# Two orders moved in the first attention: GpSimd's mask, split and latent subtraction, and VectorE's latent maxima

**Profile.** The page is one execution under the profiler, slowest core; times in us unless marked ns, Lnnn a source line. Parts: engine busy times, 40 slices in busy tenths (PEclk is TensorE's granted clock), DMA queues, the critical chain, the costliest instruction groups (busy, mean ns, idle before and its releaser), DMA issues. The chain is left out here.

```text
span 300.3 us, 7157 instructions; the slowest of 8 cores (297.0 to 300.3 us)
## 1 busy us (share of the span) xinstructions
PE 251.1 (84%) x2831; PEld 184.6 (61%) x2831; DVE 203.7 (68%) x485; ACT 177.3 (59%) x334; POOL 170.9 (57%) x156
## 2 busy tenths in 40 slices
PE   6899873999788755877978877979899999999982
PEld 2355552666335243656756654759798787999981
DVE  5466382427677763889996899755966984668553
ACT  3458924355323374888974796765837568666660
POOL 2244069970000089999999849586702754656662
PEclk9799997799999996999995999999999999999998
DMA  5999842017000000000000001556300000000000
GB/s 146 256 174 172 215 146 72 2 25 118 0 0 2 0 1 3 0 2 0 3 2 0 2 2 54 169 179 173 134 2 3 0 2 3 2 0 3 20 0 19
DMA packets 7489, 15.84 MB, mean 53 GB/s; under 512 B 2048, under 2 KB 4256, under 8 KB 7200
## 3 DMA queue, kind: packets, MB, share of 16 engines
q1 hardware_dynamic: 6320, 10.95, 12.4%
q0 software_dynamic: 432, 3.93, 8.1%
q10 hardware_dynamic: 704, 0.50, 0.7%
HBM read 19.05 MB, written 0.26 MB: 64 GB/s over the span
## 5 line engine op out<-in xcount | busy, mean ns | idle before, releaser
L783 PE MATMUL ps<-region 64*128 64x256 bf16 (+7 forms) x524 | 55.3, 268 | 9.9 <-DVE mxw L1627 5.8
L496 POOL TENSOR_TENSOR region<-stage,region 128x512 bf16<-128x512 f32 x32 | 37.2, 1165 | 36.2 <-ACT region L759 36.0
L783 PE MATMUL ps<-masks_b,ident_b 128*128 128x128 bf16 (+2 forms) x258 | 46.9, 289 | 5.1 <-DVE mv L1354 2.6
L783 PE MATMUL ps<-xh,gu_b 128*128 128x256 bf16 x384 | 48.1, 273 | 0.8 <-DVE stage L1831 0.6
L783 PEld LDWEIGHTS ps<-region 64*128 64x128 bf16 (+3 forms) x524 | 30.4, 98 | 23.7 <-DVE mxw L1627 8.0
L783 PEld LDWEIGHTS ps<-xh,gu_b 128*128 128x128 bf16 x384 | 35.9, 98 | 5.9 <-DVE stage L1831 2.4
L1831 DVE TENSOR_TENSOR stage<-region,ps 128x256 f32<-128x256 f32 x64 | 26.4, 418 | 19.5 <-ACT region L765 18.6
L783 PEld LDWEIGHTS ps<-masks_b,ident_b 128*128 128x128 bf16 x258 | 20.2, 100 | 25.5 <-issue 11.3
L765 ACT ACTIVATE region<-ps 128x256 f32<-128x256 f32 x64 | 24.2, 385 | 16.6 <-PE ps L783 16.2
L1428 DVE TENSOR_REDUCE mxb<-ps 128x2 bf16<-128x512 f32 (+1 forms) x28 | 18.3, 686 | 17.2 <-PE ps L783 16.9
L1627 DVE TENSOR_REDUCE mxw<-ps 128x2 bf16<-128x512 f32 (+3 forms) x32 | 25.7, 825 | 5.3 <-PE ps L783 5.1
(11 more groups left out here) (221 smaller groups left out, 505.5 us busy)
## 6 DMA issues: line engine op xcount, KB each, us to landing
gu_b<-in_gu POOLq DMA_DIRECT2D x1, 2048.0 KB, 23.7
first_w<-in_gu SPq DMA_DIRECT2D x4, 512.0 KB, 3.6
stage<-in_gu SPq DMA_DIRECT2D x4, 512.0 KB, 3.9
stage<-in_wqkv SPq DMA_DIRECT2D x2, 512.0 KB, 14.3
first_w<-in_down SPq DMA_DIRECT2D x2, 512.0 KB, 4.1
stage<-in_down SPq DMA_DIRECT2D x2, 512.0 KB, 3.8
down_b<-in_down POOLq DMA_DIRECT2D x1, 1024.0 KB, 9.4
wqkv_b<-in_wqkv POOLq DMA_DIRECT2D x1, 768.0 KB, 11.6
```

Source lines behind the costliest of these rows:

```text
L496: pool.tensor_tensor(h1[:, m % 4, 1, :], h1f[:, m % 4, :], h1[:, m % 4, 0, :], ALU.subtract)\
L783: return pe.matmul(o, l, r, start=start, stop=stop, skip_group_check=True)
```

**Old kernel.**

| what | before |
|---|---|
| median of 3 runs | 303.28 us (302.39 to 303.91) |
| profiled execution, its own time | 302.14 us |
| its span on the slowest core | 300.3 us (cores 297.0 to 300.3) |
| TensorE busy | 251.1 us (84%) |
| VectorE busy | 203.7 us (68%) |
| ScalarE busy | 177.3 us (59%) |
| GpSimd busy | 170.9 us (57%) |

**Computes.**

```python
# 16 heads of 8, window of 128 keys, S = 512
scores = where(allowed, einsum(q, k) * scale, NEG); local = softmax(scores) @ v
# latent branch: 64 pooled tokens, 4 heads of 8
lscores = einsum('bhsd,bhld->bhsl', rq, rk) * lscale
lscores = where(lat_allowed, lscores, NEG)
lattn = softmax(lscores)                      # minus the maximum, exp, over the sum
remote = (lattn @ rv) @ rout_w + rout_b
gate = sigmoid(local @ gl_w + remote_h @ gr_w)
mixed = gate * local + (1 - gate) * remote_h
```

**Change tried.** On GpSimd the keys of group 3 are masked before the first split, not after the subtraction, and the subtraction of the latent maxima comes before the third split, not after it. On VectorE `latent_in` comes ahead of the three row maxima of head 4, and the latent maxima come in step 5, behind its two row maxima. No instruction is added or left out.

```diff
@@ gpsimd
             mask_keys(1)
             mask_keys(2)
-            for k in range(QKV_CHUNKS):
-                split_chunk(k)
+            mask_keys(3)
+            split_chunk(0)
+            split_chunk(1)
             pool.wait_ge(lmx_ready, 1)
             pool.tensor_tensor(lpf, lpf, lat_bc(lmx), ALU.subtract).then_inc(ls_ready, 1)
-            mask_keys(3)
+            split_chunk(2)
             pool.wait_ge(lsum_ready, 1)
@@ vector
             for h in range(H):
+                if h == LS_AT + 1:
+                    latent_in()
                 for n in units0_beside(h):
                     max0(n)
-                if h == LS_AT + 1:
-                    latent_in()
+                if h == LS_AT + 2:
                     latent_maxima()
                 if h == GAM_AT + 1:
                     thresholds()
```

**Estimate beforehand.** No engine was short of time; a chain through GpSimd, ScalarE and TensorE set the pace. The 4.3 us alone gave 299.0 us, both terms 297.0 us; taking most of the second, it predicted 297.5 us, range 295.8 to 300.0 us.

**Outcome.** Faster: a run takes 1.4% less time than it did.

The changed kernel took 299.65 us (median of 4 runs, 299.26 to 299.84) against 303.6 us for the kernel before in the same rounds, which is the median of four runs with one of 317.06 us among them; the other three have a median of 303.28 us. Without that run the ratio is 0.9861, with a 95% interval of 0.9828 to 0.9893: faster by 1.4%, or 4.2 us, where the medians 303.28 and 299.65 us are 3.6 us apart. The forecast was 297.5 us with a range to 300.0 us. The direction and the range held, and the middle was 2 us too low. The profiled execution took 299.84 us, with a span of 298.0 us on its slowest core.

A forecast was written before the change was run, and what follows sets the result against it.

The forecast's parts named there:

- The first term: Chain to the latent exponential: subtraction ends at 43.9 instead of 48.2 us, exponential, copy and TensorE follow, 4.3 us gained.
- That the gain reaches the end: After the chain: nothing later waits for a transfer keeping its own time, so 4.3 us alone gives 299.0 us.
- The second term: TensorE behind its idle gap: with the gap cut to about 2 us the clock may hold, up to 2 us more.
- The masked keys: GpSimd, before the first split: the last masked keys fill time spent waiting for the first chunk, so they push nothing.
- The way to end slower: VectorE and GpSimd hold each other up, low clock enters second attention: about 305.5 us; chance 0.03 slower by over 0.5%.

**Why the prediction was right in direction and range, and 2 us too low.**

**The cause of the gain.** Before, GpSimd waited for the third weight chunk and split it (2.13 us) ahead of subtracting the latent maxima, which had been ready since 41.75 us. ScalarE's latent exponential waited for the subtraction, the copy of the first four heads' values stood behind that, and TensorE idled for the copy. The main cause of the gain is that the third split and the wait for its chunk left this chain. Moving that split alone gave 298.19 us against 303.01 us, ratio 0.9856, no less than the whole change (0.9861). The changed kernel with that split put back gave 302.61 us, ratio 0.9987, no gain. By the medians the split's move alone gained 4.8 us, and 5.4 us in a repeat (302.77 to 297.41 us, undisturbed runs), where the whole change gained 3.6 and 3.9 us; so the other two moves brought nothing, and may have cost about 1 us.

**The first term, 4.3 us for the shorter chain: right in its mechanism, and 0.5 to 1.3 us too large over all cores.** It was read from core 3, where the subtraction was to start at about 42 us and TensorE's turn (the transposes of the first four heads' values) 4.3 us earlier. Core 3 gave 42.18 us and 50.57 - 46.44 = 4.1 us. The mean of the eight cores gave 3.0 us in the first profile of the changed kernel, since the first chunk landed 0.8 us later than before. In a second profile of the changed kernel it landed as before, and the mean was 50.04 - 46.20 = 3.8 us. That the gain reaches the end held too: at the next transposes, those of the latent probabilities, the changed kernel was 55.90 - 52.36 = 3.5 us ahead in the mean, and 3.9 us (52.00) in the second profile, and the medians of the time gained 3.6 and 3.9 us.

**The second term, up to 2 us for the clock, of which the forecast took 1.5 us: this step failed, because the gap stayed longer than it said.** The forecast had said that TensorE's gap ahead of the turn shrinks to about 2 us, and that the clock may then hold. The price was right. With TensorE kept busy by dummy matmuls, the stretch from the turn to the latent transposes fell from 5.86 to 3.67 us in the kernel before, and the time by 2.0 us (303.01 to 300.46 us, 2.6 us, by the medians). But the changed kernel got little of that: the stretch took 5.32 us in its first profile and 5.80 us in the second, a gain of 0.5 and 0.1 us. In the first profile the clock held on cores 3 and 7, with gaps of 1.80 and 1.40 us and 3.68 us for the stretch. On the other six the gap was 2.71 to 5.35 us and the stretch took 5.20 to 6.55 us. In the second all eight gaps were 2.72 to 4.14 us and the clock fell on every core.

That it may hold at about 2 us is borne out. With gaps of 1.29 to 2.00 us (these two cores, and all 16 of the two profiles with the split's move alone) it was 1.00 through the whole stretch on 13 of 18 cores. With gaps of 2.71 to 8.35 us it was so on none of 30, and its mean over the stretch was 0.54 to 0.72.

The granted clock of such a fall is seen in the kernel before on core 3: after a gap of 4.54 us it was 0.50 from 52 to 56 us, the 1.2 GHz level, and 0.96 in the next 4 us. The same stretches of the changed kernel on this core, at 1.00 (columns: window, its length, and for PE, PEld, DVE, ACT and POOL the busy us and instructions, then the clock, DMA share and GB/s):

```profile
48.00:52.00 4.00, 4.00 (x55) 2.91 (x54) 2.02 (x4) 1.88 (x3) 3.99 (x3) 1.00 0.23 89
52.00:56.00 4.00, 4.00 (x50) 2.63 (x49) 2.06 (x4) 2.34 (x4) 3.76 (x3) 1.00 0.01 2
```

The Trainium skill, "TensorE: Matmul & The Clock Gate", Part 1, says that "the default state is throttled, and activity releases the throttle"; the 0.50 behind the gap of before and the 1.00 of every kernel whose gap was filled agree.

**Why the gap stayed long.** The forecast gave its 2 us without a working, from rows of core 3 alone, whose gap of 4.54 us was among the shorter ones; the mean of the eight cores was 5.43 us. Core 3 came out at 1.80 us as forecast, and the mean at 3.14 and 3.51 us. The gap also shrank by less than the chain, since TensorE came to it sooner, which the forecast didn't price. Taking the mean idle time from the mean start of the turn, TensorE arrived at 44.61 us before, and at 43.89 and 42.69 us in the two profiles of the changed kernel. With the split's move alone it arrived at 44.64 and 44.94 us, and the gap was 1.73 us in the mean. The traces point to VectorE: in the kernel before and in the one with the one move its row maxima of steps 5 and 6 stand behind the latent maxima, and TensorE waits for them on the way: on core 3 of the kernel before 0.56 us for the masked latent scores and 0.98 us for a row maximum, and at neither place after the change. The two waits of before:

```profile
39.46 1.08 PE L783 MATMUL ps<-region,vmem 128*32 128x128 f32 x28 [0.56 <-DVE region L1454]
...
42.40 0.39 PE L783 MATMUL ps<-masks_b,ident_b 128*128 128x512 bf16 x1 [0.98 <-DVE mxb L1428]
```

VectorE's order was not run by itself, so that it is the cause isn't shown.

**The masked keys.** That they cost nothing where they went held: in the changed kernel with the split put back, the first split began at 37.48 us (37.64 before) and the time was unchanged. Left behind the subtraction they stand ahead of the latent scaling. With the split's move alone TensorE waited 0.88 or 0.89 us for that scaling on six of 16 cores, and in the changed kernel on none.

**The way to end slower** was VectorE and GpSimd holding each other up and a low clock in the second attention, at 305.5 us. The first exists (below), but it ended with the second split on which the subtraction waited anyway. The second brought no steady loss: from the first projection of the second attention to the end the cores took 195.7 us in the mean before, and 196.3 and 194.9 us in the two profiles of the changed kernel.

**What to carry to other kernels.**

An engine's in-order queue puts work with a transfer behind it in front of whatever comes next: a split whose result is needed some 50 us later, one place too early, cost 4 to 5 us through two other engines. When a chain is shortened, size its gain by the chain on several cores, and treat the clock behind an idle gap as a separate term with its own condition. Whether the gap shrinks enough depends on when TensorE arrives at it, and an order that lets it arrive earlier only makes the gap longer and may cost the clock. So run the move that shortens the chain by itself: here it alone was at least as fast as all three together. A few dummy matmuls in the gap price that term directly: 2.0 us here.

**What the runs showed of the hardware that was not expected.**

**A tiny VectorE operation can last until the GpSimd instruction beside it ends.** The first fence has the last step of the latent maxima on core 5 of the changed kernel (16 elements per partition) beside the second split; the second, from core 0 of the kernel with the one move, a product of 64 elements beside the third split.

```profile
41.66 2.12 POOL L369 TENSOR_TENSOR wqkv_b<-first_w,wqkv_b 128x1024 bf16<-128x1024 f32 x1
...
42.26 1.56 DVE L1473 TENSOR_SCALAR lmx<-lmx 128x16 f32<-128x16 f32 x1
...
48.17 0.17 DVE L1478 TENSOR_SCALAR lsum<-lsum 128x16 f32<-128x16 f32 x1
...
48.55 0.16 DVE L1449 TENSOR_TENSOR region<-region,c_small 128x64 f32<-128x64 f32 x1
```

```profile
46.36 2.13 POOL L369 TENSOR_TENSOR wqkv_b<-stage,wqkv_b 128x1024 bf16<-128x1024 f32 x1
...
46.63 1.95 DVE L1449 TENSOR_TENSOR region<-region,c_small 128x64 f32<-128x64 f32 x1
...
48.50 0.30 DVE L1509 COPY vmem<-ps 128x144 f32<-128x144 f32 x1
...
48.90 0.38 PE L784 MATMUL ps<-masks_b,ident_b 128*128 128x512 bf16 x1 [0.57 <-issue]
```

The step took 1.56 us and ended at 43.82 us, with the split (43.78 us); an equal one beside no GpSimd work took 0.17 us. The product took 1.95 us instead of 0.16 us and ended at 48.58 us, with the split at 48.49 us. Behind it stood the copy that TensorE's next row scores need. So from the turn of the first values to that of the latent probabilities such cores took 4.40 to 4.42 us at the full clock, against 3.68 us. The Trainium skill, "SBUF — State Buffer", in "SBUF: two separate sides", calls the pair of ports that VectorE and GpSimd share an exclusive lock, held for the whole instruction; these ends agree. Not every overlap shows it: beside the masking of keys (43.67 to 46.76 us, core 0 of the repeat of the one move) the same two operations took 0.17 and 0.16 us.

**The same pause drops the clock on one core and not on another.** From the turn of the gated rows to the first projection of the second attention, nearly every core took 23.8 us or 25.4 us. In one profile of the changed kernel core 3 took 25.38 us and core 5 took 23.80 us. Stretches of core 3 and then of core 5, counted from where the gate ends on each (columns as above):

```profile
73.00:76.00 3.00, 1.83 (x10) 1.60 (x11) 0.40 (x2) 1.80 (x2) 0.66 (x2) 0.86 0.00 0
76.00:79.00 3.00, 3.00 (x7) 1.00 (x7) 1.89 (x11) 0.37 (x2) 0.00 (x0) 0.50 0.00 0
```

```profile
76.30:79.30 3.00, 1.80 (x13) 1.45 (x13) 0.43 (x2) 1.77 (x2) 0.65 (x2) 1.00 0.00 0
79.30:82.30 3.00, 3.00 (x13) 1.17 (x13) 2.52 (x14) 0.40 (x2) 0.00 (x0) 1.00 0.00 0
```

TensorE was busy 1.83 and 1.80 of 3 us ahead, and then had 0.50 on one core and 1.00 on the other. In the last profile with the split's move alone six of eight cores took the longer way, in that of the changed kernel beside it three. Between these two executions this used up the 0.66 us by which the first had been ahead at the latent turn (51.34 against 52.00 us). What makes one core fall and another not stays open.
